# Queries, keys and values: whole-tile high and low halves, interleaved products, and position terms stored from two queues

**Profile.** How to read it: one execution, slowest core, us unless ns; L and a number is a source line. 1 busy time by engine, 2 the same in 40 slices (tenths; PEclk the granted TensorE clock), 3 DMA queues, 4 the chain that set the end, 5 groups by cost and what they waited for, 6 DMA issues and landing times. The chain is left out here.

```text
span 3803.1 us, 66407 instructions
## 1 busy us (share of the span) xinstructions
PE 3146.3 (83%) x20240; PEld 1407.1 (37%) x20240; DVE 2664.5 (70%) x5142; ACT 2032.5 (53%) x2719; POOL 278.2 (7%) x363
## 2 busy tenths in 40 slices
PE   4748999986999999464899998346999996869998
PEld 2422222233666666341222223221222224636666
DVE  5458899966666666445889896638999974556555
ACT  3516677764433333341667676343777773455554
POOL 0010111110000000001011111001111110000000
PEclk9759999997999999675999999576999998979999
DMA  2274667742000000037476764010111111020000
GB/s 59 99 173 83 139 133 144 142 92 72 21 0 0 0 0 0 25 102 173 82 139 131 140 141 98 8 67 27 48 51 44 53 40 28 1 63 9 4 8 13
DMA packets 179968, 251.98 MB, mean 66 GB/s; under 512 B 50974, under 2 KB 73646, under 8 KB 179850
## 3 DMA queue, kind: packets, MB, share of 16 engines
q1 hardware_dynamic: 155642, 213.65, 25.4%
q0 software_dynamic: 13104, 17.60, 2.3%
q10 hardware_dynamic: 11104, 19.28, 1.4%
HBM read 182.80 MB, written 66.65 MB: 66 GB/s over the span
## 5 line engine op out<-in xcount | busy, mean ns | idle before, releaser
L734 DVE TENSOR_REDUCE c1att_mx<-c1att_m 128x1 f32<-128x512 f32 x768 | 493.9, 685 | 64.9 <-PE c1att_m L672 59.7
L734 DVE TENSOR_REDUCE c0att_mx<-c0att_m 128x1 f32<-128x512 f32 x768 | 493.4, 685 | 61.9 <-PE c0att_m L672 56.8
L734 DVE TENSOR_REDUCE f1att_mx<-f1att_m 128x1 f32<-128x512 f32 x768 | 493.3, 685 | 26.5 <-PE f1att_m L672 21.8
L973 ACT ACTIVATE c1att_p<-c1att_s 128x1024 f32<-128x1024 f32 x384 | 372.1, 1021 | 155.7 <-PE c1att_s L687 155.6
L973 ACT ACTIVATE c0att_p<-c0att_s 128x1024 f32<-128x1024 f32 x384 | 372.1, 1021 | 151.9 <-PE c0att_s L687 151.7
L973 ACT ACTIVATE f1att_p<-f1att_s 128x1024 f32<-128x1024 f32 x384 | 372.1, 1021 | 119.6 <-PE f1att_s L687 118.6
L1392 ACT ACTIVATE f_s<-f_u 128x512 f32<-128x512 f32 x192 | 114.6, 597 | 373.5 <-PE f_u L1317 373.5
L1481 DVE SCALAR_TENSOR_TENSOR f_h<-f_u,f_s 128x512 f32<-128x512 f32 x192 | 132.6, 691 | 149.5 <-ACT f_s L1392 145.6
L1400 ACT ACTIVATE moe_h<-moe_u,moe_bu 128x512 f32<-128x512 f32 x192 | 136.5, 711 | 175.8 <-PE moe_u L1317 93.8
L700 PE MATMUL c1att_o<-c1att_p,c1att_vs 128*32 128x512 f32 x1536 | 208.5, 615 | 0.6 <-ACT c1att_p L973 0.6
L700 PE MATMUL c0att_o<-c0att_p,c0att_vs 128*32 128x512 f32 x1536 | 207.5, 613 | 0.6 <-ACT c0att_p L973 0.6
(11 more groups left out here) (488 smaller groups left out, 5963.4 us busy)
## 6 DMA issues: line engine op xcount, KB each, us to landing
xt<-rel_parts SPq DMA_DIRECT2D x256, 128.0 KB, 7.4
xt<-qk_parts SPq DMA_DIRECT2D x192, 128.0 KB, 5.0
y<-rel_parts SPq DMA_DIRECT2D x128, 128.0 KB, 5.4
y<-qk_parts SPq DMA_DIRECT2D x96, 128.0 KB, 4.8
c0att_qm<-rel_parts SPq DMA_DIRECT2D x144, 64.0 KB, 2.2
c1att_qm<-rel_parts SPq DMA_DIRECT2D x144, 64.0 KB, 2.2
rel_parts<-c0qkv_rhi SPq DMA_DIRECT2D x48, 128.0 KB, 2.3
rel_parts<-c0qkv_rlo SPq DMA_DIRECT2D x48, 128.0 KB, 2.3
```

Of the source, the lines that this page charges most:

```text
L734: dve.tensor_reduce(mx[:, n:n + 1], bank[:, :], AX.X, ALU.max).then_inc(s_mx, 1)
L973: act.activation(pr[h][kt % 2][:, :], sps[h][:, :], ACT.Exp).then_inc(s_e, 1)
```

**Old kernel.**

| what | value |
|---|---|
| median of 3 runs | 3806.86 us |
| the profiled execution | 3804.64 us, span 3803.1 us |
| PE, DVE, ACT busy | 83%, 70%, 53% of the span |
| `c0qkv`: first matmul starts | 54.63 us after the span's start |
| last copy of queries and keys starts (ACT) | 150.87 us |
| first copy of position terms starts (ACT) | 156.26 us |
| last position-term store is issued (SPq) | 229.87 us, two stores in 1.24 us |
| next stage issues its first load (SPq) | 235.03 us |
| granted TensorE clock, 95 to 153 us | 0.82 |
| granted clock, 156 to 161 us, k = 0 | 0.95 |
| granted clock, 191 to 198 us, k = 1 | 0.50 |
| `f1qkv` and `c1qkv` | each row of the projection within 3% of that of `c0qkv` in busy time |

**Task.**

```python
B, H, W, DIM, NH = (4, 32, 32, 192, 12)            # HD = 16 numbers per head
qkv = x @ qkv_w.T + qkv_b                          # 4096 tokens x 576
q, k, v = qkv.reshape(b, hw, 3, NH, hd).transpose(2, 0, 3, 1, 4)
Rh, Rw = rel_pos_h[idx], rel_pos_w[idx]            # idx = i - j + 31
rel_h = einsum('bnhwc,hkc->bnhwk', r_q, Rh)        # "position terms"
rel_w = einsum('bnhwc,wkc->bnhwk', r_q, Rw)
attn = softmax(einsum('bnqd,bnkd->bnqk', q, k) * scale + rel_h + rel_w)
out = einsum('bnqk,bnkd->bnqd', attn, v)
```

**Modification.** One pair of tiles, `high` and `low`, takes the place of `queries` and `keys`: ScalarE makes one high copy of 128 partitions instead of two of 64, and VectorE one subtraction instead of two. Four PSUM banks each serve queries with keys and values, borrowed from the position terms' banks, and TensorE makes a tile of values after each group of queries and keys. The low half of the queries no longer stands under the high half, so a position term is three matmuls (12 a step) where it was two (8 a step); the tables' lower 64 partitions are zeroed by GpSimd. The buffers of the position terms are doubled in memory that is free in this stage. Their high halves are stored from ScalarE's own queue: one store behind each copy, of the kind before; SyncE's queue stores the low halves. The scratch tensor in DRAM has the kind as its first index, and attention's loads are indexed to match. The stage without position terms (`f1qkv`) takes the new projection only.

```diff
-def qkv(nc, name, parts, vt, w, scratch):
+def qkv(nc, name, parts, vt, w, scratch, spare=None):
...
-        queries, keys = m.sb("q", GROUPS * T, F16), m.sb("k", GROUPS * T, F16)
-        qp = [m.ps(f"qp{u}") for u in range(2)]
-        vp = [m.ps(f"vp{u}") for u in range(2)]
+        high, low = m.sb("high", GROUPS * T, F16), m.sb("low", GROUPS * T, F16)
         rp = [m.ps(f"rp{u}") for u in range(4)]
+        qp = [m.ps(f"qp{u}") for u in range(2)] + rp[0:2]
+        vp = [m.ps(f"vp{u}") for u in range(2)] + rp[2:4]
...
-        s_rst = [m.sem(f"rst{u}") for u in range(2)]
+        s_rst = [[m.sem(f"rst{k}{u}") for u in range(2)] for k in range(2)]
...
-            rhi = [m.sb(f"rhi{k}", T, F16) for k in range(2)]
-            rlo = [m.sb(f"rlo{k}", T, F16) for k in range(2)]
+            rhi, rlo = ([[m.sb(f"{n}{k}", T, F16)[:, :], t[:, k * T:(k + 1) * T]] for k in range(2)]
+                        for n, t in zip(("rhi", "rlo"), spare))
...
+        def store_rel(queue, g, k, b, half, part, bufs):
+
+            rows = scratch["rel"][k, b * NH + g * GH:b * NH + (g + 1) * GH, half, part]
+            queue.dma_start(rows.rearrange("h r n -> r h n"),
+                            bufs[k][g % 2][C1 * half:C1 * (half + 1), b * L:(b + 1) * L]
+                            ).then_inc(s_rst[k][g % 2], 16)
...
-                        sp.wait_ge(s_lo, 2 * n)
+                        sp.wait_ge(s_lo, (2 * b + 1) * GROUPS + g + 1)
+                        for s, at_row in ((0, 0), (1, GW)):
+                            for part, buf in enumerate((high, low)):
+                                sp.dma_start(scratch["qk"][s, row:row + GH, part, :, :],
+                                             buf[at_row:at_row + GW, g * T + b * L:g * T + (b + 1) * L]
+                                             ).then_inc(s_st, 16)
...
-                                for part, buf in enumerate((rhi[k], rlo[k])):
-                                    for half in range(2):
-                                        rows = scratch["rel"][g * GH + b * NH:(g + 1) * GH + b * NH, k, half, part]
-                                        sp.dma_start(rows.rearrange("h r n -> r h n"),
-                                                     buf[C1 * half:C1 * (half + 1), b * L:(b + 1) * L]
-                                                     ).then_inc(s_rst[k], 16)
+                                for half in range(2):
+                                    store_rel(sp, g, k, b, half, 1, rlo)
                 sp.wait_ge(s_st, 64 * B * GROUPS)
                 if rel:
-                    for u in range(2):
-                        sp.wait_ge(s_rst[u], 256 * GROUPS)
+                    for k in range(2):
+                        for u in range(2):
+                            sp.wait_ge(s_rst[k][u], 256 * (2 - u))
 
...
+                pool.wait_ge(s_init, 2)
+                for i, t in enumerate(th + tl if rel else ()):
+                    pool.memset(t[GW:P, :], 0.0).then_inc(s_zero, 1)
+                    pool.wait_ge(s_zero, i + 2)
...
+                def turned(c, g):
+
+                    cols, wide, n = slice(c * CHUNK, (c + 1) * CHUNK), slice(g * P, (g + 1) * P), c * GROUPS + g
+                    if n >= 4:
+                        pe.wait_ge(s_hi, n - 3)
+                    bank = qp[n % 4][:, :]
+                    pe.matmul(bank, ah[:, wide], xa_hi[:, cols], start=True, stop=False)
+                    pe.matmul(bank, al[:, wide], xa_hi[:, cols], start=False, stop=False)
+                    pe.matmul(bank, ah[:, wide], xa_lo[:, cols], start=False, stop=False)
+                    pe.matmul(bank, bh[:, wide], xb[:, cols], start=False, stop=False)
+                    pe.matmul(bank, bl[:, wide], xb[:, cols], start=False, stop=True).then_inc(s_qk, 1)
+
+                def values(t):
+
+                    if t >= 4:
+                        pe.wait_ge(s_vt, t - 3)
+                    bank, tokens = vp[t % 4][:, 0:C], slice(t * P, (t + 1) * P)
+                    pe.matmul(bank, xa_hi[:, tokens], ah[:, 2 * C:W], start=True, stop=False)
+                    pe.matmul(bank, xa_hi[:, tokens], al[:, 2 * C:W], start=False, stop=False)
+                    pe.matmul(bank, xa_lo[:, tokens], ah[:, 2 * C:W], start=False, stop=False)
+                    pe.matmul(bank, xb[:, tokens], bh[:, 2 * C:W], start=False, stop=False)
+                    pe.matmul(bank, xb[:, tokens], bl[:, 2 * C:W], start=False, stop=True).then_inc(s_v, 1)
+
                 for c in range(CHUNKS):
-                    cols = slice(c * CHUNK, (c + 1) * CHUNK)
                     for g in range(GROUPS):
-                        n = c * GROUPS + g
-                        wide = slice(g * P, (g + 1) * P)
-                        if n >= 2:
-                            pe.wait_ge(s_hi, 2 * n - 2)
-                        bank = qp[n % 2][:, :]
-                        pe.matmul(bank, ah[:, wide], xa_hi[:, cols], start=True, stop=False)
-                        pe.matmul(bank, al[:, wide], xa_hi[:, cols], start=False, stop=False)
-                        pe.matmul(bank, ah[:, wide], xa_lo[:, cols], start=False, stop=False)
-                        pe.matmul(bank, bh[:, wide], xb[:, cols], start=False, stop=False)
-                        pe.matmul(bank, bl[:, wide], xb[:, cols], start=False, stop=True).then_inc(s_qk, 1)
-                    for t in range(4 * c, 4 * c + 4):
-                        if t >= 2:
-                            pe.wait_ge(s_vt, t - 1)
-                        bank = vp[t % 2][:, 0:C]
-                        tokens = slice(t * P, (t + 1) * P)
-                        pe.matmul(bank, xa_hi[:, tokens], ah[:, 2 * C:W], start=True, stop=False)
-                        pe.matmul(bank, xa_hi[:, tokens], al[:, 2 * C:W], start=False, stop=False)
-                        pe.matmul(bank, xa_lo[:, tokens], ah[:, 2 * C:W], start=False, stop=False)
-                        pe.matmul(bank, xb[:, tokens], bh[:, 2 * C:W], start=False, stop=False)
-                        pe.matmul(bank, xb[:, tokens], bl[:, 2 * C:W], start=False, stop=True).then_inc(s_v, 1)
+                        turned(c, g)
+                        values(4 * c + g)
+                    values(4 * c + GROUPS)
                 if not rel:
                     return
-                pe.wait_ge(s_tabs, 4)
-                pe.wait_ge(s_wh, 6)
-                pe.wait_ge(s_lo, 2 * CHUNKS * GROUPS)
+                pe.wait_ge(s_tabs, 2)
+                pe.wait_ge(s_zero, 5)
+                pe.wait_ge(s_vt, TILES)
+                pe.wait_ge(s_lo, CHUNKS * GROUPS)
                 for g in range(GROUPS):
-                    q = queries[:, g * T:(g + 1) * T]
+                    top, rest = high[:, g * T:(g + 1) * T], low[:, g * T:(g + 1) * T]
                     for k in range(2):
                         for qq in range(8):
                             n = g * 16 + 8 * k + qq
@@ -382,9 +395,11 @@
                             for j in range(4):
                                 r = 4 * qq + j
                                 reach = slice((SIDE - 1 - r) * GH, (2 * SIDE - 1 - r) * GH)
+                                wh, wl = th[k][:, reach], tl[k][:, reach]
                                 out = row_bank(rp[qq % 4], k, j)
-                                pe.matmul(out, th[k][:, reach], row_of(q, k, r), start=True, stop=False)
-                                ins = pe.matmul(out, tl[k][:, reach], row_of(q, k, r), start=False, stop=True)
+                                pe.matmul(out, wh, row_of(top, k, r), start=True, stop=False)
+                                pe.matmul(out, wl, row_of(top, k, r), start=False, stop=False)
+                                ins = pe.matmul(out, wh, row_of(rest, k, r), start=False, stop=True)
                             ins.then_inc(s_rel, 1)
...
             @block.vector
@@ -400,23 +415,20 @@
                 dve.tensor_scalar(bias[:, :], bqk[:, :], scale[:, 0:1], None, ALU.mult).then_inc(s_bias, 1)
                 dve.wait_ge(s_bias, 2)
                 for c in range(CHUNKS):
-                    for g in range(GROUPS):
-                        n = c * GROUPS + g
-                        cols = at(c, g)
-                        dve.wait_ge(s_qt, n + 1)
-                        dve.wait_ge(s_hi, 2 * n + 2)
-                        dve.tensor_tensor(queries[GW:P, cols], qt[n % 3][0:GW, :], queries[0:GW, cols],
-                                          ALU.subtract).then_inc(s_lo, 1)
-                        dve.tensor_tensor(keys[0:GW, cols], qt[n % 3][GW:P, :], keys[GW:P, cols],
-                                          ALU.subtract).then_inc(s_lo, 1)
-                    for t in range(4 * c, 4 * c + 4):
+                    for j in range(4):
+                        t = 4 * c + j
                         dve.wait_ge(s_v, t + 1)
                         b, kt = t // KT, t % KT
```

(58 more changed lines are left out.)

**Forecast.** Projection bounded by engines taking turns, then by TensorE's matmuls; position terms by TensorE in kind 1, ScalarE in kind 0. Sum: -50 in the last projection, -50 + 22 in each of two stages, about -106, so 3701 us, 3668 to 3750.

**After the run.** The edit saved 3.1% of the run time.

The changed kernel takes 3691.68 us (median of 4 runs, 3682.84 to 3700.75), the kernel before 3807.51 us (4 runs): a ratio of 0.9692, 95% interval 0.9664 to 0.972, 116 us less. The forecast was 3701 us.

The account below looks back on a forecast made before the run.

Parts of the forecast that it names:

- TensorE's pace: Projection: TensorE's 35 matmuls bound a chunk, 15 of 512 columns and 20 of 192, 4.9 us at the upper clock.
- it stays up when the idle time goes: Projection: TensorE's clock was expected to stay up once the engines' idle time vanishes.
- The saving: Projection: 8 chunks go from 100 us to about 45 plus 8 to 10, about 50 us off each of three stages.
- the 8 to 10 us added for stores or tables: Projection: 8 to 10 us beyond the 45 us for 8 chunks, where the stores or the tables hold it.
- ScalarE's work: Projection: with one high copy, ScalarE needs about 3.7 us a chunk, less than TensorE's 4.9.
- Two banks each make the engines take turns: Projection before: cause given for ScalarE's 38.3 us and TensorE's 34.8 us of idle; 8 chunks last 100 us.
- The last projection: Stage without position terms (`f1qkv`): the new projection was to take off 50 us.
- what sets their pace: Position terms, kind 1: TensorE sets the pace; a step of 12 matmuls takes 2.79 us, against 1.86 for 8.
- 22 us lost: Position terms: 101 us where it was 79, a loss of 22 us in each of two stages.
- the 93 forecast: Position terms before the last stores: 29 + 32 + 32 = 93 us; then 8 us for 8 stores on two queues.
- the 28 forecast: Each of two stages with position terms: 50 us off the projection, 22 us lost in the position terms.
- The other side: Projection clock stays low, only 18 us saved; ScalarE's issues take twice as long, position terms lose 32: 3817 us; slower: 0.03.

**Why the prediction was right in its sum, and wrong in some of its terms.**

**The main cause** is the projection, and it was forecast: before the change TensorE, ScalarE and VectorE waited for each other in every chunk of 512 tokens (12.67 us); after it TensorE runs almost without a gap (94% busy, where it was 59%), 4.89 us a chunk. In the two stages with position terms that takes off 57 us each (99.2 to 41.9 and 41.7). Runs show what it rests on. With the old banks and order put back, and the single copies kept, a chunk took 7.41 us and the whole 3737 us; with the copies in halves again, and the banks and order kept, 6.80 us and 3745 us; the changed kernel takes 3692 us. So either part alone gives 37 to 38 of the 57 us, and both are needed for the rest: without the single copies ScalarE is the pace, 3 x 2.27 us, and without the new schedule TensorE waits 1.71 us a chunk for VectorE, which is late with the values.

**TensorE's pace: right.** 35 matmuls at the upper clock were to take 4.9 us a chunk; 4.89 was measured. Of the clock it was said that it stays up when the idle time goes: granted 0.80 before, 0.95 after, and 1.00 from 10 us on. The saving was sized low, 50 us for 57: the 8 to 10 us added for stores or tables did not show in these two stages (and 100 less 45 less 8 to 10 is 45 to 47, not 50). ScalarE's work was put too low, 3.7 us a chunk; it was 4.4 (4.89 less 0.46 of idle), which left it nearer to setting the pace than forecast, but did not let it. The Trainium skill, page "TensorE: Matmul & The Clock Gate", section "Part 1: The HAM clock gate (the "warmup" mystery)", says that the throttled state is the default and that activity releases it; the trace agrees, 0.50 in a stretch behind 4.35 us of idle and 1.00 where no wait is over 1.71 us. The trace has another case beside it: in the first block of position terms by columns the profile shows TensorE busy for 22.30 of 22.30 us, at a mean of 0.56.

**"Two banks each make the engines take turns": only half of it.** Two banks with the new order took 3690.6 us, four banks with the old order 3689.7 us, the same as the changed kernel. It is two banks together with the old order that hurt, and with them the slower copies: they made TensorE's wait 4.35 us long instead of 1.71, and it then worked at half the clock. From its first value behind the wait to ScalarE's next copy it took 3.95 us (104.17 to 108.12) before the change, and 2.12 (78.15 to 80.27) with the single copies alone. So of the 5.3 us a chunk that single copies save with the old schedule (12.67 less 7.41), by this division of the traces 2.5 are ScalarE's own instructions (its three groups take 6.76 and 4.24 us), 1.8 the clock, and 0.9 what is left, in which one subtraction of 0.69 falls away.

**The last projection, the stage without position terms: wrong, 34 us saved instead of 50.** The step that failed is the allowance of 8 to 10 us "where the stores or the tables hold it": the stores held this stage 18 us longer than before. The projection got 52 us shorter there too (90.5 to 38.1 from first to last group), but from the last group on the stage needed 39.0 us where it had needed 20.8: 48 stores of 128 KB, 1.2 us each, at 102 GB/s, are 58 us, longer than the projection that feeds them. Before the change the same stores had time to drain between batches. They use a quarter of the DMA engines (share 0.26), since each is a transfer of 4 heads by 16 rows; with the scratch tensor laid out so that the same store is 64 rows in one dimension, it took 0.64 us, this stage 58.4 us instead of 87.3, and the kernel 3661.5 us. The Trainium skill, page "DMA: Bandwidth & Descriptors", section "Rules for kernel authors", says that an outermost dimension smaller than 16 confines a DMA to at most that many engines, which is this case: 4, and a quarter of 16.

**The position terms: right in what sets their pace, slightly too dear, 22 us lost for 19 and 18.** A step of kind 1 (the terms by columns) was to take 2.79 us and took 2.80. Without the product of the low query halves the position terms took 77.8 us instead of 97.9, so the third product explains the whole loss. Two parts of the sum were off and partly cancelled: to the end of the last copy it was 86.5 us for the 93 forecast, and from there to the next stage 11.4 for 8. What the second queue and the doubled buffers gain was not isolated; from the start of the last copy to the next stage it is 12.0 us, where it was 15.5. SyncE's queue stored queries and keys until 28 us into the position terms, a backlog that the prediction did not see. It cost nothing in these stages: with those stores spread over the DMA engines, the queue's first store of position terms went at 6 us, and the position terms took 97.8 us instead of 97.9.

**What the one-tile layout is worth by itself was not forecast.** It saves copies and subtractions, and it is what makes the third product necessary. With the copies in halves again the three stages took 44 us more; without the third product they took 41 us less. A kernel with the new banks and order and the old layout was not run; added up, these two runs give an estimate for it within 3 us of the changed kernel by the traces, and 11 us by the ratios. By that estimate the new banks, order, buffers and queue are worth nearly the whole gain, and the layout little or nothing; in the last stage, where the stores set the end, it saves 2.7 us.

**The sum hit by compensation, which is luck.** The two stages with position terms gained 38 and 41 us for the 28 forecast, 23 more in all, and the last one 16 less. Of the 23, 15 come from the projection and 7 from the position terms; the 16 are slow stores behind a projection that had itself sped up as forecast.

**The other side did not happen.** The clock did not stay low in the projection, and ScalarE's issues of stores took 0.55 us mostly, up to 1.7 for a few where both queues were busy, not twice 0.64.

**What to carry to other kernels.**

When engines wait for each other in turn, look at how many instructions lie between two uses of a buffer as well as at how many buffers there are: reordering with two banks was worth as much as four banks, and both together gave only 37 of 57 us until the copying engine was faster than TensorE. A copy of 64 partitions costs as much as one of 128, so a layout that lets one instruction do both halves can be worth an extra matmul where TensorE waits, and must be counted against it where TensorE sets the pace; here it saved 20 us a stage in the projection and cost 20 in the position terms. After speeding up a producer, price the stores behind it at their own measured rate over the new length: if their sum exceeds it, they are the stage.

**What the runs showed of the hardware that was not expected.**

- A store of 128 KB whose DRAM side is 4 heads x 16 rows moved at 102 GB/s (share of the 16 DMA engines 0.26), the same bytes as 64 rows at 205 GB/s (2408 to 2413 us of that run, share 0.88).
- TensorE's clock fell while the profile shows no idle time of it: in the first block of kind 1 after the change it was busy 22.30 of 22.30 us and the mean granted clock was 0.56. In that kind the 128 columns of a moving operand lie 32 bytes apart, and matmuls start 0.23 us apart. In kind 0, whose columns lie together in runs of 16, they start 0.11 us apart at the lower level (before the change, at 155.81 and 155.91 us) and 0.055 at the upper (after it, around 101.5 us).
- The Trainium skill, page "SBUF — State Buffer", section "Door 1: The DMA port swizzle (why `[64,N]` ≈ `[32,N]`)", speaks of lines of 16 bytes, each crossing of which is paid for. Kind 1 crosses one at every column, and 0.23 against 0.11 us at the same clock fits that; no run here changed the stride alone, so the cause was not isolated.
- The position terms' stores moved 190 GB/s from one queue (176.5 to 198.7 us before) and 230 GB/s from two (126.5 to 137 us after).
